# Adaptive-norm attention block on eight cores: longer TensorE warm-up, own tiles transposed in pairs around the modulation matmuls, token and value-weight loads moved to ScalarE's queue

**Profiler page.** How to read it: one execution, slowest core, us unless ns; L and a number is a source line. 1 busy time by engine, 2 the same in 40 slices (tenths; PEclk the granted TensorE clock), 3 DMA queues, 4 the chain that set the end, 5 groups by cost and what they waited for, 6 DMA issues and landing times.

```text
span 77.6 us, 1340 instructions; the slowest of 8 cores (74.4 to 77.6 us)
## 1 busy us (share of the span) xinstructions
PE 67.9 (87%) x474; PEld 53.6 (69%) x474; DVE 55.9 (72%) x162; ACT 29.2 (38%) x55; POOL 42.2 (54%) x53
## 2 busy tenths in 40 slices
PE   3993099999999399999969999999999999989950
PEld 1330099987897299845325799979988997869730
DVE  1026750287948999899998599999998635988840
ACT  0610011694799739926030735210040046182200
POOL 2005136057472998994910799999999920600000
PEclk9999755599999999999999999999999999999998
DMA  0879718999984100000000000000000000000034
GB/s 9 175 118 304 249 33 190 272 221 322 368 199 122 26 13 0 0 0 0 0 8 0 0 0 0 0 0 8 0 0 4 0 0 0 4 0 13 0 135 135
DMA packets 4858, 5.69 MB, mean 73 GB/s; under 512 B 1129, under 2 KB 3698, under 8 KB 4850
## 3 DMA queue, kind: packets, MB, share of 16 engines
q1 hardware_dynamic: 4018, 4.54, 21.7%
q10 hardware_dynamic: 832, 1.05, 5.3%
HBM read 5.06 MB, written 0.52 MB: 72 GB/s over the span
## 4 chain that ended last, share of the span: by engine, by line
PE 44%; DVE 21%; ACT 15%; DMA 11%; issue 4%; POOLq 1%; ACTq 1%; POOL 0%; DVEq 0%
DMA wmod_sb<-in_wmod 11%; PE pQ L960 8%; DVE prod L616 5%; PE pS L816 5%; PE pA L972 4%; ACT hT_hi L404 3%; PE pA L960 3%; PE pA L864 3%; ACT pA L410 3%; PE pS L938 3%; PE pQ L864 2%; PE pQ L1003 2%; DVE prod L658 2%; PE pS L896 2%; PE pA L842 2%
## 5 line engine op out<-in xcount | busy, mean ns | idle before, releaser
L531 DVE BATCH_NORM_STATS2 bn<-xs 128x6 f32<-128x256 f32 x12 | 4.3, 414 | 6.8 <-DMA xs<-in_x 6.8
L658 DVE TENSOR_TENSOR prod<-pS,vals 128x512 f32<-128x512 f32 x15 | 9.2, 683 | 0.0
L344 POOL TENSOR_TENSOR prod<-probs,vals 128x512 f32<-128x512 f32 x8 | 9.1, 1168 | 0.0
L616 DVE TENSOR_TENSOR prod<-pQ,keys_own 128x512 f32<-128x512 f32 x14 | 8.9, 681 | 0.0
L960 PE MATMUL pQ<-circ_sb,prod 128*128 128x128 f32 x66 | 7.9, 273 | 0.0
L337 POOL TENSOR_TENSOR prod<-queriesT,keys_back 128x512 f32<-128x512 f32 (+1 forms) x6 | 7.1, 1201 | 1.3 <-ACT keys_back L397 1.3
L307 POOL TENSOR_TENSOR vareps<-mv,lnc 128x2 f32<-128x2 f32 (+2 forms) x7 | 1.5, 217 | 11.4 <-DVE mv L534 11.4
L960 PEld LDWEIGHTS pQ<-circ_sb,prod 128*128 128x128 f32 x66 | 7.4, 142 | 0.1
L329 POOL TENSOR_TENSOR wqkv_lo<-wqkv_sb,wqkv_hi 128x512 fp32r<-128x512 f32 x3 | 3.8, 1282 | 6.2 <-ACT wqkv_hi L416 4.7
L922 PE MATMUL pS<-prod,sel_sb 128*32 128x256 f32 x96 | 6.4, 385 | 0.9 <-DVE prod L616 0.9
L337 POOL TENSOR_TENSOR prod<-queriesT,keys_own 128x512 f32<-128x512 f32 (+1 forms) x5 | 5.8, 1183 | 1.5 <-DVE xhat L540 1.5
(11 more groups left out here) (137 smaller groups left out, 170.9 us busy)
## 6 DMA issues: line engine op xcount, KB each, us to landing
xs<-in_x SPq DMA_DIRECT2D x2, 512.0 KB, 6.8
wmodT_sb<-in_wmodT SPq DMA_DIRECT2D x1, 1024.0 KB, 10.8
xs<-in_x SPq DMA_DIRECT2D x2, 256.0 KB, 5.9
wmod_sb<-in_wmod ACTq DMA_DIRECT2D x1, 512.0 KB, 8.3
wqkv_sb<-in_wqkv ACTq DMA_DIRECT2D x1, 512.0 KB, 8.4
wqkv_sb<-in_wqkv SPq DMA_DIRECT2D x1, 256.0 KB, 7.3
wproj_sb<-in_wproj SPq DMA_DIRECT2D x1, 256.0 KB
wbase_sb<-in_wbase SPq DMA_DIRECT2D x1, 256.0 KB
```

Source lines behind the costliest of these rows:

```text
L344: g_.tensor_tensor(prod[h][k][:, :].rearrange("p (a d) -> p a d", d=DH), probs[h][:, k, :].unsqueeze(2).broadcast_to([P, PH, DH]), values_ ...
L531: ins = v.bn_stats(bn[:, i, t, :], src[:, t, :])
L616: v.tensor_tensor(prod[h][k][:, :].rearrange("p (a t) -> p a t", a=HALVES), pQ[:, :, h * PW:(h + 1) * PW], keys, ALU.mult).then_inc(qkv_do ...
L658: v.tensor_tensor(prod[h][k][:, :].rearrange("p (a d) -> p a d", d=DH), pr.unsqueeze(2).broadcast_to([P, PH, DH]), values_at(h, k), ALU.mult)\
```

**Starting point.**

- Time, median of 3 runs: 78.88 us (78.51 to 79.21)
- Profiled execution: its time: 79.5 us
- its span on the slowest core (core 0): 77.6 us
- spans of the eight cores: 77.6, 74.4, 77.4, 74.5, 75.6, 75.9, 76.2, 77.3 us
- their mean granted TensorE clock: 0.953, 1.000, 0.952, 0.994, 1.000, 0.978, 0.978, 0.953
- busy on core 0: PE 67.9 us (87%), DVE 55.9 (72%), POOL 42.2 (54%), ACT 29.2 (38%)
- warm-up on core 0: 14 matmuls, 5.28 us, from 1.19 us on

**Task.**

```python
mod = (silu(c) @ wmod).reshape(2, 6, 1, -1)          # c: 2x256, wmod: 256x1536
sa, ca, ga, sb, cb, gb = (mod[:, i] for i in range(6))
ga, gb = (sign(g) * maximum(abs(g), 0.25) for g in (ga, gb))
h = layernorm(x) * (1 + ca) + sa                     # x: 2 x 2048 x 256
x = x + ga * attention(h)                            # 16 heads; a token sees 12 distances only
h = layernorm(x) * (1 + cb) + sb
x = x + gb * ffn(h)     # base 256x256 + shared rank 16 + top 2 of 6 routed rank-16 adapters
```

**Change tried.** The warm-up has 22 matmuls instead of 14. VectorE normalises the first two own tiles before it takes the statistics of the other two. TensorE transposes the first two own tiles (both halves) ahead of the modulation's sixteen matmuls and the other two behind them, where it did all four behind them. The loads of group 1's tokens, the value weights and group 0's tokens are issued from ScalarE's queue behind the qk weights and biases, without a wait. The matrix `circ` is loaded in two halves: the identity between the two loads of own tokens, the shifting half later. The rest of SyncE's loads wait for group 1's tokens (`ld_x[2]`), where they followed the loads that waited for `wmod`.

```diff
--- before.py
+++ after.py
@@ -81,8 +81,8 @@
 LNS = LN_FIRST + NPC
 SPLIT = [1, 0, 2]
 MC = 4 * HALVES
-LN_DONE = {2: 2, 1: 3, 0: 4}
-WARM = 14
+LN_DONE = {1: 3, 0: 4}
+WARM = 22
 
 
 def build(nc, x, cT, wmod, wmodT, wqkv, bqkv, wproj, bproj, wbase, wdown, wup, rb, circ, sel, mask, maskrow, lower,
@@ -203,7 +203,7 @@
         qkv_done, qkp_done, scores_full, scoresT_done, stok_full = (sem(n) for n in (
             "qkv_done", "qkp_done", "scores_full", "scoresT_done", "stok_full"))
         ssub_done, exp_done, probs_done = (sem(n) for n in ("ssub_done", "exp_done", "probs_done"))
-        shifted, queries_done = sem("shifted"), sem("queries_done")
+        shifted, queries_done, ld_shift = sem("shifted"), sem("queries_done"), sem("ld_shift")
         pvv_done, pvp_done, presum_done, attn_full, attnT_done = (sem(n) for n in (
             "pvv_done", "pvp_done", "presum_done", "attn_full", "attnT_done"))
         y_full, x1_done, h2_full, h2T_done, down_full = (sem(n) for n in (
@@ -253,26 +253,24 @@
             slot = BACK_SLOTS + h * PT - (DIST[k] if k >= NV else 0)
             return max(VALS.index((s // OWN, s % OWN // 2)) for s in range(slot, slot + PT)) + 1
 
+        wqkv_v = wqkv.rearrange("(k p) n -> p k n", p=P)
+        x_v = x.rearrange("p (s c) -> p s c", c=D)
+
         block = ctx.enter_context(nc.Block())
 
 
         @block.sync
         def _(sp):
-            wqkv_v = wqkv.rearrange("(k p) n -> p k n", p=P)
-            x_v = x.rearrange("p (s c) -> p s c", c=D)
-
             def load_x(i):
                 first, n = LN_SLOTS[i]
                 sp.dma_start(xs[:, first:first + n, :], x_v[:, first:first + n, :]).then_inc(ld_x[i], 16)
 
             load_x(0)
+            sp.dma_start(circ_sb[:, 0:P], circ[:, 0:P]).then_inc(ld_ident, 16)
             load_x(1)
-            sp.dma_start(circ_sb[:, :], circ).then_inc(ld_ident, 16)
-
-            sp.wait_ge(ld_mod, 16)
-            load_x(2)
-            sp.dma_start(wqkv_sb[:, :, 2 * D:3 * D], wqkv_v[:, :, 2 * D:3 * D]).then_inc(ld_v, 16)
-            load_x(3)
+
+            sp.wait_ge(ld_x[2], 16)
+            sp.dma_start(circ_sb[:, P:2 * P], circ[:, P:2 * P]).then_inc(ld_shift, 16)
             sp.dma_start(wmodT_sb[:, :, :], wmodT.rearrange("(c p) n -> p c n", p=P)).then_inc(ld_modT, 16)
             for dst, src in ((sel_sb[:, :, :], sel), (mask_sb[:, :], mask), (maskrow_sb[:, :, :], maskrow)):
                 sp.dma_start(dst, src).then_inc(ld_score, 16)
@@ -392,6 +390,10 @@
         def _(act):
             s = nc.scalar
 
+            def load_x(i):
+                first, n = LN_SLOTS[i]
+                act.dma_start(xs[:, first:first + n, :], x_v[:, first:first + n, :]).then_inc(ld_x[i], 16)
+
             def keyq_out(kind, g, m, dst, bias):
                 act.wait_ge(keyq_full, KEYQ.index((kind, g, m)) + 1)
                 s.activation(dst, keyq_bank(kind, m)[:, :], ACT.Identity, bias=bias).then_inc(keyq_read, 1)
@@ -468,9 +470,11 @@
 
             act.dma_start(cT_sb[:, :], cT).then_inc(ld_c, 16)
             act.dma_start(wmod_sb[:, :, :], wmod.rearrange("(k p) n -> p k n", p=P)).then_inc(ld_mod, 16)
-            act.dma_start(wqkv_sb[:, :, 0:2 * D], wqkv.rearrange("(k p) n -> p k n", p=P)[:, :, 0:2 * D])\
-                .then_inc(ld_qk, 16)
+            act.dma_start(wqkv_sb[:, :, 0:2 * D], wqkv_v[:, :, 0:2 * D]).then_inc(ld_qk, 16)
             act.dma_start(bqkv_sb[:, :], bqkv).then_inc(ld_qk, 16)
+            load_x(2)
+            act.dma_start(wqkv_sb[:, :, 2 * D:3 * D], wqkv_v[:, :, 2 * D:3 * D]).then_inc(ld_v, 16)
+            load_x(3)
             act.wait_ge(ld_c, 16)
             s.activation(silu[:, 0, :], cT_sb[:, :], ACT.Exp, scale=-1.0).then_inc(expc_done, 1)
             act.wait_ge(ld_qk, 32)
@@ -745,8 +749,8 @@
             v.memset(warm_sb[:, :], 0.0).then_inc(warm_set, 1)
             stats_slots(0)
             silu_columns()
+            normalise_slots(0)
             stats_slots(1)
-            normalise_slots(0)
             normalise_slots(1)
             shift_scale()
             stats_slots(2)
@@ -830,15 +834,22 @@
                     ins = t_.transpose(pG[:, n * P:(n + 1) * P], gcols[:, n, :], ident)
                 ins.then_inc(gates_full, 1)
 
+            def own_transposes(i):
+
+                pe.wait_ge(xhat_done, i + 1)
+                first, n = LN_SLOTS[i]
+                for k in range(HALVES):
+                    for slot in range(first, first + n):
+                        at = (slot - BACK_SLOTS) * P
+                        ins = t_.transpose(pT[k][:, at:at + P], xhat[:, slot, k * P:(k + 1) * P], ident)
+                    if i == 1:
+                        ins.then_inc(hT_full, 1)
+
             def norm_transposes(g):
-                if g != OWNG:
-                    pe.wait_ge(xhat_done, LN_DONE[g])
+                pe.wait_ge(xhat_done, LN_DONE[g])
                 for k in range(HALVES):
-                    if g != OWNG:
-                        pe.wait_ge(lo_done, HALVES * (GROUPS.index(g) - 1) + k + 1)
+                    pe.wait_ge(lo_done, HALVES * (GROUPS.index(g) - 1) + k + 1)
                     for t in range(OWN):
-                        if g == OWNG and k == 0 and t % PT == 0:
-                            pe.wait_ge(xhat_done, t // PT + 1)
                         ins = t_.transpose(pT[k][:, t * P:(t + 1) * P], xhat[:, g * OWN + t, k * P:(k + 1) * P],
                                            ident)
                     ins.then_inc(hT_full, 1)
@@ -934,6 +945,7 @@
 
 
                 pe.wait_ge(probs_done, h + 1)
+                pe.wait_ge(ld_shift, 16)
                 for k in range(1 - h, NV):
                     ins = t_.matmul(pK[h][:, k * PH:(k + 1) * PH], circ_sb[:, SHIFT[k]:SHIFT[k] + P],
                                     probs[h][:, k, :], start=True, stop=True)
@@ -1018,11 +1030,12 @@
                 ins.then_inc(y2_full, 1)
 
             warm_up()
+            pe.wait_ge(ld_ident, 16)
+            own_transposes(0)
             pe.wait_ge(silu_done, 1)
             pe.wait_ge(ld_mod, 16)
             shift_scale()
-            pe.wait_ge(ld_ident, 16)
-            norm_transposes(2)
+            own_transposes(1)
             silu_rows()
             project_start("K", 2)
             project_start("Q", 2)
```

**Estimate beforehand.** The slowest of eight cores sets the end: on core 0, matmuls ending at 11.6 us, then columns and transposes, put hT_hi at 12.2 instead of 14.3. Counting 2.0 us of 78.88 gave 76.9 us, range 75.5 to 78.4.

**After the run.** Change in run time: +1.8%.

The changed kernel took 80.39 us (median of 4 runs, 79.78 to 80.64) against 78.75 us before: a ratio of 1.0175, 95% interval 1.0101 to 1.0249. It is slower by more than the noise, though an interval that holds 2% leaves open whether by more or less than that. The profiled execution took 80.19 us. Medians and ranges are of all executions, while ratios leave out those in which one die (cores 0 to 3, or 4 to 7) ran longer at a lower clock than the other, or which were over 1.5% slower than the kernel's fastest, so the medians do not divide to the ratio exactly.

A forecast was written before the change was run, and what follows sets the result against it.

The forecast's parts named there:

- the longer warm-up keeps the clock up to the modulation: Core 0, TensorE before the modulation: eight added matmuls fill the gap (3.0 us), so its matmuls take 2.0 us, not 3.75.
- the other four tile transposes 0.5 us beside them, so hT_hi starts near 12.2: Core 0, behind the modulation's matmuls: transposes run beside the modulation columns (0.3 us); hT_hi starts 2.1 us sooner than 14.3.
- the sum: Core 0 up to hT_hi: matmuls end at 11.6 us, then columns and transposes; 2.1 us sooner, counted as 2.0 us.
- I expect full clock through this stretch: Core 0, TensorE from warm-up through modulation and first transposes: clock stays at 2.4 GHz, with added matmuls lasting to about 9.5 us.
- The named rival: Loads at the start: unwaited tokens and value weights delay modulation and qk weights 3 us; kernel 80.0 us; slower given 0.07.
- group 1's tokens 2 us sooner: Group 1's token loads, no longer waiting for wmod: arrive about 2 us sooner, but add little alone.

**Why the prediction was wrong.**

The forecast was 76.9 us, faster; measured were 80.39 us, ratio 1.0175.

**Main cause.** The change loads the identity between the two pairs of own tokens, so the second pair is third on SyncE's queue and VectorE starts its statistics 1.8 us later (mean 9.33 us instead of 7.50). TensorE, done with the modulation at 11.15 us, waits 2.77 us on the slowest core, of which about 1.1 us come from GpSimd's subtraction stretching that pair's normalisation there, and 0.8 to 1.9 us on the others. On two or three cores of each execution the granted clock falls to 1.2 GHz once more. With the second pair asked for ahead of the identity and the transposes behind the modulation, and all else as changed, the kernel took 77.71 us, ratio 0.990. With the transposes alone put back, so that only the order of the two loads differs from that kernel, the second pair still came at 8.7 to 9.4 us, TensorE still waited 2.46 us on core 0, and the two comparable executions took 80.20 and 79.27 us.

**Right: the longer warm-up keeps the clock up to the modulation.** Its sixteen matmuls took 1.95 us on core 0 instead of 3.75. The longer warm-up alone gave full clock on all cores and 77.65 us, ratio 0.992.

**The step that failed: "the other four tile transposes 0.5 us beside them, so hT_hi starts near 12.2".** This took the second pair for ready when the modulation ends. It had been, under the old order: `xhat` was done by 11.3 us even on core 0. The diff that moved its load was described, but the sum never asked when that load would now land. It landed at 9.90 us, `xhat` was done at 13.86 and hT_hi started at 14.71.

**Also missed: the clock can fall again in a new gap.** "I expect full clock through this stretch" counted only the gap ahead of the modulation. With six matmuls on zeros put into the new one every core stayed at 0.99 or above in eight of ten executions, and the kernel took 78.61 us, ratio 1.001, or 1.003 with all ten counted: of the 1.75% lost, 1.4 to 1.6 points came back, though the tokens were nearly as late. From the changed kernel (1.0175) to the one with its load order repaired (0.990) it is 2.8 points, so the late load is the origin, and the clock it lets fall is about half of the price.

**The size was too large even where the mechanism held.** The sum was 2.0 us; the longer warm-up alone gave 0.7 (78.35 to 77.65). The gain was taken from the slowest core of one execution, 77.6 us, and that execution (79.5 us) was slower than most: in the 17 later ones of the same kernel the slowest core's span was 75.9 to 77.2 us, median 76.5, and with the longer warm-up it was 75.4 to 76.2, median 75.8. The new floor is other cores: in the one traced execution the longest spans, 75.4 to 75.7 us, are those of the cores whose group 1 tokens land at 14.2 to 14.5 us.

**The named rival had the number and not the main cause.** It said that the early loads would compete with all weights, that these would land 3 us later, and 80.0 us. With those loads back behind the wait the kernel still took 79.89 us, ratio 1.020. In the changed kernel the modulation's weights landed sooner (8.7 us on core 0 instead of 9.5), and ScalarE's rounding of the qk weights began 0.8 us later in the mean (10.49 to 12.13 us instead of 10.03 to 11.31). The forecast had group 1's tokens 2 us sooner; VectorE took them up 1.0 us sooner in the mean (13.1 us instead of 14.1). The early loads seem to have a price too: with the order repaired, hT_hi waits for that rounding on four of eight cores, while the statistics of group 1's tokens start at 11.5 to 13.2 us instead of 12.6 to 15.6 before. No run separates the two: the kernel with the early loads and the order repaired (0.990) and the longer warm-up alone (0.992) cannot be told apart.

**What to carry to other kernels.**

When a diff reorders a queue, write down the new landing time of every load from all that now stands ahead of it: the load that moved back one place is the one to price, and a small load that goes ahead (64 KB here, used 3 us after it landed) can still put a needed one off by more than 1 us. Closing a TensorE gap ahead of a stage is worth nothing if the next input opens another behind it; follow the engine to the next wait before you count on its clock. And a gain read off the slowest of eight cores ends where the second slowest group begins, so read that group's wait too.

**What the runs showed of the hardware.**

Two VectorE `tensor_scalar` of 128x256 float32 took 0.73 us together, and 1.68 to 1.83 us when GpSimd's float32 `tensor_tensor` of 1.26 to 1.42 us began beside the first of them; one of the two is stretched, to 1.35 to 1.51 us instead of 0.41 (the second, to 1.48 us, in the changed kernel on core 0). Where GpSimd began only 0.44 us after the first, behind its end, VectorE kept its 0.74 us and GpSimd's took 1.43 us instead of 1.27 (changed kernel, core 6). In the kernel with the later tokens and the value weights back on SyncE's queue the stretch came on all eight cores; with GpSimd there held back until they were done, all eight were at 0.73 or 0.74 us. The Trainium skill, "SBUF — State Buffer", Who interferes with whom, says that `tensor_scalar` in its two-port mode and GpSimd share a pair of ports, and that the one that starts first holds it for its whole instruction. The traces agree with the waiting: on core 0 the second instruction of VectorE ends 0.15 us after GpSimd's (12.45 and 12.30 us with those loads back on SyncE's queue, 13.86 and 13.71 us with the whole change). Who starts first can't be read from the starts alone: with those loads back, on core 2, VectorE's stretched instruction (10.18 us, taking 1.51) is recorded 0.10 us ahead of GpSimd's, and still ends 0.15 us after it.

The clock did not follow the length of TensorE's gap alone. With those loads back on SyncE's queue, cores 0 and 4 fell to 0.978 after waits of 2.42 and 2.66 us, while core 5 waited 2.49 us and kept 1.000; the changed kernel's core 6 fell after a wait of 1.9 us. With the order of the loads repaired, core 7 fell after waits of 0.41 and 1.21 us. What else decides it stays open.

Issuing three more loads held ScalarE's first activation back: it started at 6.3 to 6.6 us in the changed kernel, 4.0 to 5.6 us before.
